# Two heads' position tables interleaved element by element, from one product through memory to the scores

### What does this kernel compute?

```python
rel = jnp.arange(t)[None, :] - jnp.arange(t)[:, None]
rel_pos = jnp.clip(rel + ATT_SPAN, 0, 2 * ATT_SPAN - 1)      # ATT_SPAN = 128
p2c_pos = jnp.clip(-rel + ATT_SPAN, 0, 2 * ATT_SPAN - 1)
scores = jnp.einsum('bhqd,bhkd->bhqk', Q, K) * scale
c2p = jnp.einsum('bhqd,shd->bhqs', Q, pos_key) * scale
c2p = jnp.take_along_axis(c2p, rel_pos[None, None, :, :], axis=-1)
p2c = jnp.einsum('bhkd,shd->bhks', K, pos_query) * scale
p2c = jnp.swapaxes(jnp.take_along_axis(p2c, p2c_pos[None, None, :, :], axis=-1), -1, -2)
probs = jax.nn.softmax(scores + c2p + p2c, axis=-1)
ctx = jnp.einsum('bhqk,bhkd->bhqd', probs, V)
```

### What does the change do?

Two heads become one unit. A row of the tables holds position s of head 0, position s of head 1, position s+1 of head 0, and so on, for 2 x 256 elements. One product over all 128 partitions makes a block of 128 such rows: the position weights are laid out block-diagonally, with zeros where one head's rows meet the other's columns. The rows go to memory and come back at twice the length, so every transfer moves runs twice as long and there are half as many. The scores of one head read every second element of CS and PS. The buffers hold a pair and exist twice instead of four times; tables are made three pairs ahead, in the four tiles of a pair's second head. The weights `tab` double in size, with the zeros stored and loaded too.

```diff
-        tab = sb("su_tab", [P, 2, 2, S])
+        tab = sb("su_tab", [P, 2, 2, 2 * S])
...
                 for i, src in ((0, full[:, :]), (1, delta[:, 2, :])):
                     link(nc.vector.tensor_scalar(part[:, i, :], src, rmask[:, 2 * i:2 * i + 1], None, ALU.mult))
-                    ins = nc.vector.scalar_tensor_tensor(
-                        out=tab[:, g % 2, i, :], in0=src, scalar=rmask[:, 2 * i + 1:2 * i + 2],
-                        in1=part[:, i, :].bitcast(F32), op0=ALU.mult, op1=ALU.add)
-                    link(ins)
+                    for h, r in enumerate((slice(0, P // 2), slice(P // 2, P))):
+                        ins = nc.vector.scalar_tensor_tensor(
+                            out=tab[r, g % 2, i, :].rearrange("p (s h) -> p s h", h=2)[:, :, h], in0=src[r, :],
+                            scalar=rmask[r, 2 * i + 1:2 * i + 2], in1=part[r, i, :].bitcast(F32),
+                            op0=ALU.mult, op1=ALU.add)
+                        link(ins)
...
         TURNS = B
         TILES = H * TT
         SLOTS = 8
-        NB = 4
+        NB = 2
         LOAD = 6
-        AHEAD = 4
-        SHEAR = 3
+        AHEAD = 3
+        WRITE = 2
+        PAIR = 2 * TT
         LEAD, TLEAD = TT + 2, TT
         ident = sb("at_ident", [P, P])
-        tri = sb("at_tri", [P, 2, P])
-        tri_val = sb("at_tri_val", [P, 2, TT - 1, P])
+        tri = sb("at_tri", [P, 2, 2 * P])
+        tri_val = sb("at_tri_val", [P, 2, TT - 1, 2 * P])
         st = [sb(f"at_st{u}", [P, 2, T], F32R) for u in range(SLOTS // 2)]
-        tab = sb("at_tab", [P, PAIRS, 2, S], F32R)
+        tab = sb("at_tab", [P, PAIRS, 2, 2 * S], F32R)
         val = [sb(f"at_val{u}", [P, PAIRS // 2, TT, 2 * DKS]) for u in range(2)]
-        genC = [sb(f"at_genC{i}", [P, TT, S]) for i in range(NB)]
-        genP = [sb(f"at_genP{i}", [P, TT, S]) for i in range(NB)]
-        CS = [sb(f"at_CS{i}", [P, TT, T]) for i in range(NB)]
-        PS = [sb(f"at_PS{i}", [P, TT, T]) for i in range(NB)]
+        genC = [sb(f"at_genC{i}", [P, TT, 2 * S]) for i in range(NB)]
+        genP = [sb(f"at_genP{i}", [P, TT, 2 * S]) for i in range(NB)]
+        CS = [sb(f"at_CS{i}", [P, TT, 2 * T]) for i in range(NB)]
+        PS = [sb(f"at_PS{i}", [P, TT, 2 * T]) for i in range(NB)]
...
-        def use(it, n, slots):
-            return it * (H // slots) + n // slots
+        def head_use(it, n):
+            return it * (H // SLOTS) + n // SLOTS
+        def use(it, p):
+            return it * (PAIRS // NB) + p // NB
+        def of_head(row, h):
+            return row.rearrange("p (k h) -> p k h", h=2)[:, :, h]
+        def next_block(t):
+            return (t // PAIR + AHEAD, t % PAIR - TT) if t % PAIR >= TT else None
         def steps():
             for k in range(TILES):
-                t = k + LEAD
-                g = t - TT + 1
-                yield k, t, k + TLEAD, g // TT + AHEAD, g % TT if g % TT < 2 else None
-        before = {TT - 1: (0, AHEAD, 0), TT: (0, AHEAD, 1)}
+                yield k, k + LEAD, k + TLEAD, next_block(k + LEAD)
...
-            def write(it, n):
-                i = n % NB
-                size = TT * P * PITCH
+            def write(it, p):
+                i = p % NB
+                size = 2 * TT * P * PITCH
                 for k, (t, src) in enumerate((("scrC", genC), ("scrP", genP))):
-                    sp.wait_ge(fixed, at(it * 2 * H + 2 * n + k + 1))
-                    sp.wait_ge(sheared[k][i], dma_at(PIECES * use(it, n, NB)))
-                    sp.dma_start(d[t][i, P:P + size].rearrange("(t p n) -> p t n", p=P, n=PITCH)[:, :, 0:S],
-                                 src[i][:, :, :]).then_inc(written[k][i], 16)
-            def shear(it, n):
-                i = n % NB
-                size = TT * P * PITCH
-                sp.wait_ge(biased, at(it * TILES + TT * (n - NB + 1)))
+                    sp.wait_ge(fixed, at(it * 2 * PAIRS + 2 * p + k + 1))
+                    sp.wait_ge(sheared[k][i], dma_at(PIECES * use(it, p)))
+                    sp.dma_start(d[t][i, 2 * P:2 * P + size].rearrange("(t p n) -> p t n", p=P, n=2 * PITCH)
+                                 [:, :, 0:2 * S], src[i][:, :, :]).then_inc(written[k][i], 16)
+            def shear(it, p):
+                i = p % NB
+                size = 2 * TT * P * PITCH
+                sp.wait_ge(biased, at(it * TILES + PAIR * (p - NB + 1)))
                 for k, (t, dst) in enumerate((("scrC", CS), ("scrP", PS))):
-                    sp.wait_ge(written[k][i], dma_at(use(it, n, NB) + 1))
-                    a = d[t][i, P - k:P - k + size]
+                    sp.wait_ge(written[k][i], dma_at(use(it, p) + 1))
+                    a = d[t][i, 2 * (P - k):2 * (P - k) + size]
                     for half in range(2):
                         r = 64 * half
                         b = dst[i][r:r + 64, :, :]
-                        sp.dma_start(bass.AP(b.tensor, b.offset + T + r, [list(b.ap[0]), [T + P, 2], [1, HALF]]),
-                                     bass.AP(a.tensor, a.offset + P * PITCH + r * PITCH,
-                                             [[PITCH - 1, 64], [P * PITCH, 2], [1, HALF]]))\
+                        sp.dma_start(bass.AP(b.tensor, b.offset + 2 * (T + r),
+                                             [list(b.ap[0]), [2 * (T + P), 2], [1, 2 * HALF]]),
+                                     bass.AP(a.tensor, a.offset + 2 * (P * PITCH + r * PITCH),
+                                             [[2 * (PITCH - 1), 64], [2 * P * PITCH, 2], [1, 2 * HALF]]))\
                             .then_inc(sheared[k][i], 16)
                     b = dst[i][:, :, :]
-                    sp.dma_start(bass.AP(b.tensor, b.offset, [list(b.ap[0]), [3 * T + 2 * P, 2], [1, EDGE]]),
-                                 bass.AP(a.tensor, a.offset + P,
-                                         [[PITCH - 1, P], [3 * P * PITCH - P, 2], [1, EDGE]]))\
+                    sp.dma_start(bass.AP(b.tensor, b.offset, [list(b.ap[0]), [2 * (3 * T + 2 * P), 2], [1, 2 * EDGE]]),
+                                 bass.AP(a.tensor, a.offset + 2 * P,
+                                         [[2 * (PITCH - 1), P], [2 * (3 * P * PITCH - P), 2], [1, 2 * EDGE]]))\
                         .then_inc(sheared[k][i], 16)
...
-            for n in range(AHEAD):
-                write(0, n)
-            for n in range(SHEAR):
-                shear(0, n)
+            for p in range(WRITE):
+                write(0, p)
+            shear(0, 0)
             with turns(sp) as it:
-                for n in range(H):
-                    sp.wait_ge(scored, at(it * TILES + TT * (n + 1)))
-                    load_head(it, n + LOAD)
-                    shear(it, n + SHEAR)
-                    write(it, n + AHEAD)
-                    if n == 3:
+                for p in range(PAIRS):
+                    sp.wait_ge(scored, at(it * TILES + PAIR * p))
+                    for n in range(2 * p + LOAD, 2 * p + LOAD + 2):
+                        load_head(it, n)
+                    shear(it, p + 1)
+                    write(it, p + WRITE)
+                    if p == 2:
...
-            def fix(it, n):
-                i = n % NB
-                m = it * 2 * H + 2 * n
+            def fix(it, p):
+                i = p % NB
+                m = it * 2 * PAIRS + 2 * p
                 pool.wait_ge(fixed, at(m))
-                tables = ((genC[i], slice(1, TT), slice(0, P), 0, c_out),
-                          (genP[i], slice(0, TT - 1), slice(P, S), S - 1, p_out))
+                tables = ((genC[i], slice(1, TT), slice(0, 2 * P), 0, c_out),
+                          (genP[i], slice(0, TT - 1), slice(2 * P, 2 * S), S - 1, p_out))
                 for k, (gen, r, cols, c0, out) in enumerate(tables):
-                    pool.wait_ge(out, at(m + 2))
-                    nc.gpsimd.tensor_tensor(tri_val[:, k, :, :],
-                                            tri[:, k, :].unsqueeze(1).to_broadcast([P, TT - 1, P]),
-                                            gen[:, r, c0:c0 + 1].to_broadcast([P, TT - 1, P]),
+                    pool.wait_ge(out, at(it * TT * PAIRS + TT * p + TT))
+                    both = [P, TT - 1, P, 2]
+                    nc.gpsimd.tensor_tensor(tri_val[:, k, :, :].rearrange("p t (s h) -> p t s h", h=2),
+                                            tri[:, k, :].rearrange("p (s h) -> p s h", h=2)
+                                            .unsqueeze(1).to_broadcast(both),
+                                            gen[:, r, 2 * c0:2 * c0 + 2].unsqueeze(2).to_broadcast(both),
                                             ALU.mult).then_inc(tri_made, 1)
                     pool.wait_ge(tri_made, at(m + k + 1))
                     nc.gpsimd.tensor_tensor(gen[:, r, cols], gen[:, r, cols], tri_val[:, k, :, :],
                                             ALU.add).then_inc(fixed, 1)
-            for n in range(AHEAD):
-                fix(0, n)
```

(141 more changed lines are left out.)

### Where does the old version spend its time?

How to read it: one execution, slowest core, us unless ns; L and a number is a source line. 1 busy time by engine, 2 the same in 40 slices (tenths; PEclk the granted TensorE clock), 3 DMA queues, 4 the chain that set the end, 5 groups by cost and what they waited for, 6 DMA issues and landing times. The chain is left out here.

```text
span 4817.7 us, 88331 instructions
## 1 busy us (share of the span) xinstructions
PE 3916.1 (81%) x23269; PEld 2799.7 (58%) x23269; DVE 2697.3 (56%) x6275; ACT 2458.4 (51%) x4398; POOL 2355.4 (49%) x2297
## 2 busy tenths in 40 slices
PE   6684999999999999999999956566536999999800
PEld 4563666556666566666556646555535877888600
DVE  3662444444444444444444446565535878888777
ACT  0342666656666666566666622211115877777600
POOL 0003434334434334343334307777774777777766
PEclk7895999989999999999999966666658999999955
DMA  4697999999999999999999954444477888888799
GB/s 128 210 316 226 269 280 278 275 273 273 281 280 277 280 273 280 279 278 281 275 274 282 276 166 157 160 169 169 161 275 258 281 272 275 280 279 281 257 388 407
DMA packets 826497, 1249.86 MB, mean 259 GB/s; under 512 B 77491, under 2 KB 661588, under 8 KB 817109
## 3 DMA queue, kind: packets, MB, share of 16 engines
q1 hardware_dynamic: 770980, 1081.34, 72.9%
q0 software_dynamic: 55296, 167.85, 8.7%
q10 hardware_dynamic: 176, 0.20, 0.0%
HBM read 680.95 MB, written 568.14 MB: 259 GB/s over the span
## 5 line engine op out<-in xcount | busy, mean ns | idle before, releaser
L858 DVE CUSTOM_DVE_ANT_0 at_scores<-at_bS,at_CS 128x512 f32<-128x512 f32 x1030 | 712.6, 692 | 1224.7 <-PE at_bS L917 1222.2
L814 ACT ACTIVATE at_probs<-at_scores,at_negmax 128x512 f32<-128x512 f32 x1030 | 744.2, 722 | 881.9 <-DVE at_negmax L858 877.7
L787 POOL TENSOR_TENSOR at_tri_val<-at_tri,at_genC 128x384 f32<-128x384 f32 x260 | 216.5, 833 | 1399.3 <-DVE at_genC L847 1399.1
L1764 POOL DMA_INDIRECT yk<-sx_y,sx_ids x640 | 669.4, 1046 | 298.7 <-issue 216.0
L961 PE MATMUL at_bX<-at_probsT,at_val 128*32 128x256 f32 (+1 forms) x4096 | 652.3, 397 | 4.6 <-ACT at_probsT L822 3.4
L926 PE MATMUL at_bT<-at_ident,at_probs 128*128 128x128 f32 x4112 | 636.1, 279 | 0.0
L1231 POOL DMA_INDIRECT rows<-po_hrow,po_idx x512 | 534.8, 1045 | 154.4 <-issue 150.1
L822 ACT ACTIVATE at_probsT<-at_bT 128x512 f32<-128x512 f32 x1028 | 598.7, 582 | 0.0
L917 PE MATMUL at_bS<-at_ident,at_PS 128*128 128x128 f32 x2575 | 522.0, 302 | 0.0
L926 PEld LDWEIGHTS at_bT<-at_ident,at_probs 128*128 128x128 f32 x4112 | 498.1, 144 | 0.4 <-issue 0.4
L913 PE MATMUL at_bS<-at_st 48*128 48x512 f32 (+3 forms) x1030 | 364.6, 354 | 45.2 <-DMA at_PS<-scrP 44.4
(11 more groups left out here) (280 smaller groups left out, 7358.4 us busy)
## 6 DMA issues: line engine op xcount, KB each, us to landing
scrC<-at_genC SPq DMA_DIRECT2D x260, 512.0 KB, 4.9
scrP<-at_genP SPq DMA_DIRECT2D x260, 512.0 KB, 5.7
sx_xr<-rows SPq DMA_DIRECT2D x164, 640.0 KB, 5.1
at_CS<-scrC SPq DMA_DIRECT2D x518, 160.0 KB, 3.1
at_PS<-scrP SPq DMA_DIRECT2D x518, 160.0 KB, 3.8
fi_yk<-yk SPq DMA_DIRECT2D x18, 4096.0 KB, 19.7
at_CS<-scrC SPq DMA_DIRECT2D x259, 256.0 KB, 3.5
at_PS<-scrP SPq DMA_DIRECT2D x259, 256.0 KB, 4.4
```

What stands on the lines that cost most here:

```text
L814: nc.scalar.activation(probs[t % 2][:, :], scores[t % 2][:, :], ACT.Exp, bias=negmax[:, qb:qb + 1], scale=-1.0).then_inc(exped, 1)
L858: nc.vector.tensor_tensor_reduce(out=scores[t % 2][:, :], in0=b_S[t % 2][:, :], in1=CS[n % NB][:, qb, :], scale=-SCALE, scalar=BIG, op0=AL ...
L1764: nc.gpsimd.indirect_dma_start(d["yk"], bass.IndirectOffsetOnAxis(ap=ids[j][:, t:t + 1], axis=0), y[j][:, t, :], None).then_inc(added[j % ...
```

### What were the times without the change?

| | before |
|---|---|
| profiled execution | 4819.55 us, span 4817.7 us, mean granted clock 0.873 |
| busy over the span | PE 81%, DVE 56%, ACT 51%, POOL 49% |
| attention, 2000 to 2200 us | PE 199.63 of 200 us busy, clock 0.99, DMA share 0.94, 279 GB/s |
| attention, 1600 to 1800 us | PE 195.94 of 200 us busy, clock 0.94, DMA share 0.94, 276 GB/s |
| memory queue q1, 2000 to 2200 us | 51014 packets, 55.82 MB, 94.0% of 16 engines |
| first table matmul, last one ahead of the loop's scores, first score | 411.74, 425.26, 441.24 us |

### What was predicted before the run?

In attention TensorE was taken as the bound, with DMA close behind at 0.94. 4820 less 80 for products, less 25 for waits, plus 17 for added costs gave 4732, stated as 4735 us, range 4675 to 4805.

### Did it help?

Change in run time: +1.1%.

The changed kernel takes 4872.98 us (4865.0 to 4877.6) against 4817.93 us for the kernel before, a ratio of 1.0113 (95% interval 1.0094 to 1.0132): slower by about 55 us. The profiled execution took 4877.6 us, span 4875.8 us, mean granted clock 0.867.

The account below looks back on a forecast made before the run.

Parts of the forecast that it names:

- Product of both heads at once: Attention tiles with tables: two products of 512 columns take 0.51 us against 0.67 us for four of 256, about 80 us saved.
- Waits for the sheared P table: Attention: TensorE's waits for PS, 9.7 us in 800, mostly vanish, about 25 us saved over the stage.
- Larger packets cost an engine less than two small ones: Attention's DMA: a packet of twice 1.1 KB costs less than two; share falls from 0.94 to an estimated 0.78.
- Stride of the PS weight loads: Attention scores: weight loads of PS (144 ns) reading every second element were expected to take the same time.
- way to slower: Strided PS weight loads take twice as long, 0.1 us more each, 256 us over 256 heads: about 4980 us; slower: 0.12.
- Longer prologue: Before the first score: six heads made instead of four, first write waits for a pair; with zeros, some 15 to 20 us.

### Why was the prediction wrong?

It forecast 4735 us (4675 to 4805) and faster with a chance of 0.82: 4820 for the kernel before, less 80 for cheaper table products, less 25 for waits, plus 17 for a longer start. 4873 us and slower was measured. The step that failed is that the sum counts only what lies inside a tile and the waits for tables: it has nothing for the loading of TensorE's code, which took some 180 us. Inside the tile a second step failed: strided weight loads at the same time as dense ones.

**The main cause, which the sum left out: code loading at the loop's back edge.** The change took 25 instructions out of TensorE's code ahead of the attention loop, and this moved the loop against the borders of the blocks in which code is loaded. Nine packets of 16.4 KB were then loaded in each turn (136 in the stretch from 450 to 2750 us, against 7 before), which fits 1885 instructions on nine blocks of 256 instead of eight. The 15 back edges cost a gap of 5.7 us each, gaps of 1.3 us behind them, and 7 to 24 us at a granted clock of 0.50 (226 us over the 15). With 80 idle instructions ahead of the loop and nothing else altered, the changed kernel took 4717.72 us instead of 4873, with 9 such packets: 2.1% faster than before. With 60 idle instructions the old kernel took 4898.24 us and loaded 136 packets; with 256 in the changed one the loss was back, at 4895.94 us.

The price per turn can be read from the last copy of each pair's context (count, then shortest, median and longest in ns, first and last start). Changed kernel:

```profile
L904 DVE COPY at_cx<-at_bX x128: 423/425/426, 477.8 to 2861.7; 128x256 f32<-128x256 f32 x128
```

With the loop moved by 80 instructions:

```profile
L904 DVE COPY at_cx<-at_bX x128: 423/424/426, 486.7 to 2692.4; 128x256 f32<-128x256 f32 x128
```

That is 2383.9 us against 2205.7 us, 178 us over 15 back edges, 11.9 us each. The gaps are 6.9 us of it (85.1 + 18.9 us over 15). The rest, 5 us, is the half clock: between these copies the mean granted clock is 0.95 in the first and 1.00 in the second. The kernel before needs 2319.9 us between the same copies.

**Where the time of the tiles went.** A tile is taken here from its first score product to that of the next one, and called undisturbed where the granted clock is 1.00 throughout and TensorE is idle for less than 0.1 us. Summed over 1023 tiles of each trace, in us:

| | all tiles | all at the median of the undisturbed of their kind | idle time of TensorE in the others | the rest: half clock |
|---|---|---|---|---|
| before | 2345 | 2245 | 33 | 67 |
| changed | 2399 | 2207 | 110 | 81 |
| changed, loop moved by 80 | 2221 | 2212 | 6 | 3 |
| changed, PS read densely | 2358 | 2132 | 157 | 69 |

In undisturbed tiles the change is worth only 38 us (33 in the moved kernel), not 80: 113 us are gained by the products and the rest of the tile, and 75 us are lost again by the stride.

**Product of both heads at once: right, a little undersized.** Two products of 512 columns were put at 0.51 us instead of 0.67 us for four of 256. The same stretch of a tile went from 1.20 to 1.00 us, with 0.53 us in a tile without tables: 0.47 us. That is 0.20 us in 512 tiles, 102 us rather than 80.

**Waits for the sheared P table: right, but the clock behind them was left out.** They fell from 29.1 to 3.7 us, 25 us, as forecast. But in the kernel before, the granted clock stood at 0.50 in nine spells of the loop, 133 us in all, and each began within 3 us of the end of a wait of 1.1 to 2.4 us for this table. One of them:

```profile
1683.30 0.49 PE L913 MATMUL at_bS<-at_st 48*128 48x512 f32 x1 [1.09 <-DMA at_PS<-scrP]
```

```profile
1686.00:1707.00 21.00, 21.00 (x80) 13.04 (x79) 5.36 (x14) 8.03 (x14) 7.05 (x8) 0.50 0.93 270
```

Two more waits, of 1.2 and 1.6 us, had no spell behind them. In the moved kernel one spell of some 3 us is left, and half clock costs 3 us instead of 67. The forecast has no term for these 64 us.

**Larger packets cost an engine less than two small ones: wrong.** DMA was forecast to fall from a share of 0.94 to 0.78. A packet of the queue that carries the tables cost 59 ns before (93.7% of 16 engines over 2300 us, 580931 packets) and 116 ns after (95.2%, 302664 packets), for 1.09 and 2.05 KB: 1.9 times the bytes, 2.0 times the time. The forecast reasoned from another stage's gathers of 3 KB at 121 ns, another queue and kind of transfer, and it did not carry over. In the moved kernel DMA stands at 1.005 of its share at 287 GB/s over the same stretch, so it is no longer behind TensorE but beside it. It cost little here because TensorE hardly waited for it: 199.8 of 200 us busy at full clock, 1600 to 1800 us. With the shorter tiles of dense reading it did begin to cost: 22 us for PS and 18 us for the queries and keys.

**Stride of the PS weight loads: wrong, and a large term.** "The same time" was forecast; they went from 144 to 207 ns. With PS read densely they took 143 ns and the changed kernel 4836.72 us, 36 us less. That is not the whole price, as that run waited more for memory. In undisturbed tiles without tables the stride costs 0.07 us where two such loads are made (1.85 against 1.78 us) and 0.08 us where three are (2.00 against 1.92 us), 75 us over all tiles. The prediction's way to slower was this one, priced at 256 us for 0.1 us in each load. A load became 0.06 us longer, and of some 0.16 us per tile about half showed in the tile's time. The Trainium skill, SBUF — State Buffer, has a note on SBUF "cachelines" of 16 bytes by which fp32 strides up to four elements are free; for weight loads these two runs disagree, and the measurement decides. VectorE's sum with CS agrees with it: 692 ns dense, 691 ns with every second element.

**Longer prologue: right sign, oversized.** The first score came at 447.39 us instead of 441.24 us, 6 us rather than 15 to 20.

With these terms the moved kernel is accounted for: 33 us less in the work of the tiles, 27 us less idle time, 64 us less half clock, and a first score that comes 13 us later (7 us of it are the idle transposes) make 111 us, and the profiled executions took 4819.55 and 4708.54 us. That 4718 us lies within the forecast range is in part luck: the stride took 75 us that the forecast did not have, and the clock gave back 64 us that it did not have either.

### What carries over to other kernels?

Read the instruction queue's packets and the waits put down to "issue" at a loop's first instruction before anything else when a loop of some 2000 TensorE instructions has been touched, even only ahead of it. Where packets per turn jump from none to the whole body, move the loop by idle instructions before judging the change (shortening it by a block should do as well, but was not tried); here that decided between 1.1% slower and 2.1% faster. Price a wait with the granted clock behind it, in the kernel before too: here 33 us of idle time stood beside 67 us of half clock. When a run that takes a cost away gains less than expected, see whether another wait has grown. And size a DMA saving from packets of the same queue and kind, or not at all.

### What did the runs show of the hardware?

- A TensorE loop of 1885 or 2006 instructions was either kept whole (no code packets in most turns, 5 in the whole loop of the moved kernel) or loaded whole (9 packets a turn), by its place alone, and a further move by 256 instructions instead of 80 brought the loading back. The Trainium skill, Runtime: NRT & Kernel Launch, section Instruction fetch mechanics, has the sizes that fit, but calls the store a FIFO that knows only sequential prefetch; here loops on eight blocks ran 15 back edges without being loaded again.
- Gaps of TensorE of 4.6 to 6.6 us at the back edge came with 7 to 24 us at a granted clock of 0.50, although it was fully busy for most of them: 1662 to 1686 us in the changed kernel is one of the longest. Waits of 1.1 to 2.4 us in the kernel before were followed by such spells too, of 7 to 28 us, and two such waits were not.
- Weight loads of 128 x 128 fp32 took 207 ns with every second element of SBUF and 143 ns dense, while VectorE's fp32 sum of 512 elements took 691 ns either way.
- Packets of 2.05 KB cost 116 ns of a DMA engine and packets of 1.09 KB 59 ns, nearly the same per byte, at a DMA share of 0.94 to 0.95.
